# A decoder layer's prologue reordered: x and its norm ahead of the weight splits, the fusion of the cross weights moved into batch 0

## The chip, the cores and the metric

One core of one Trainium2 chip runs the whole kernel. The metric is the device time of one execution in microseconds, of which the median over several runs is taken. The core has TensorE (PE; matrix products, with a weight load, PEld, for each), VectorE (DVE), ScalarE (ACT), GpSimd (POOL), and SyncE (SP), which here issues the DMAs.

## The reference, cut to what matters

The input x has 16 batches of 256 rows of 512 numbers. One decoder layer is computed:

```
y   = layernorm(x) * ln_w + ln_b
q,k,v = y @ wq, y @ wk, y @ wv                    # 16 heads of 32
x1  = norm(2 x + softmax(q k' / sqrt(32) + causal) v @ wo)
cross: q = x1 per head @ Wq', k, v = ctx per head @ Wk', Wv'
x2  = norm(x1 + softmax(mask(q k') / sqrt(512)) v @ Wo' + bo)
experts: the 512 best rows for each of 8 experts, gelu(x W1 + b1) W2 + b2, scaled, added
out = norm(x2 + x2 + experts)
```

## The kernel before, in words

The program has two phases: attention over 16 batches (about 1290 us) and experts (the rest). Only the attention phase's beginning is changed.

**Precision by splitting.** Where a product must be close to float32 but run at the fast fp32r rate, both factors are split in a high part (a rounded copy) and a low part (the rest), and three products are added. So wq and wk are loaded raw in two halves each, four raw tiles `raws[0..3]`; ScalarE scales wq's (L786) and makes the high parts (L788), VectorE the low parts (L636). Other products (v, wo, transposes) run on plain float32, and each such matmul stands in the profile as two instructions.

**The fusion of cross weights** (`fuse_cross`) is done once. TensorE transposes the three block diagonal cross matrices (L536), ScalarE copies them out (L794), TensorE multiplies query and key matrices into one (L539) and the value matrix into the cross output weights, four matmuls (L541), and ScalarE copies the results out (L796 to L801); VectorE makes the low part of the fused matrix (L747). The results are used first in batch 1.

**Loops.** Each engine runs its own program and is synchronised with semaphores. `steps` calls `body(i)` for i from -1 to 17. A body has two halves ("slots") of 16 positions p. In the first half self attention of batch i runs, one head per position, in the second the cross attention of batch i-1; for i = -1 there is neither, and for i = 0 no cross attention. Into each position a piece of other work is put (`fill_first`, `fill_second`): for i = -1 and p = 9 and 11 the transposes of batch 0's normed x (L474, names yt0 and yt1), then the value projection v0 (L509), and in the second half q0, q1, k0, k1 (L497) for the next batch, then the output projection wo0, wo1 (L466) of this batch. Three PSUM banks named fill serve all these in a fixed order. ScalarE takes yt out with the norm's weight and bias (L863, tile xtf), GpSimd splits xtf in xt_hi and xt_lo (L948, L950).

**Norm of y.** VectorE takes statistics (L672, L674), GpSimd the inverse root (L931, L933), VectorE applies it (L679) in place in xln.

**Stacking.** q and k are laid out for the score matmuls by 32 DMAs on SP's queue (L346), first 16 for q once q1 is split, then 16 for k; each head group's scores (L411) wait for its own DMAs.

**Order at the start.** SP issues the four raw loads, then wv, wo, wox, ws, lnwb, bo, bs, then twelve small loads of the cross matrices, and only after all four low parts are made the first x (L336), as raws[0] shares its buffer xln. TensorE waits at its start (L398, L399) for the four low parts and for all weight loads. Its first work is `fuse_cross`, at p = 0 of body -1.

Of the kernel before, what the change touches and what calls it, by code (L numbers as in the profile page):

```python
# [166 lines left out]
def attention_phase(nc, io, x2_dram, acc_dram, logit_dram):  # L167
    ctx = ExitStack()
    with ctx:
# [3 lines left out]
        def sem(name):  # L173
# [49 lines left out]
        orp = ctx.enter_context(nc.psum_tensor("outT", [P, 512], F32))  # L223
        fp = [ctx.enter_context(nc.psum_tensor(f"fill{k}", [P, 512], F32)) for k in range(3)]

        ld_qk = sem("ld_qk")
        ld_w = sem("ld_w")
        consts_pool = sem("consts_pool")
        consts_dve = sem("consts_dve")
# [45 lines left out]


        raws = [t[:, :, :].rearrange("p t d -> p (t d)").rearrange("p (c n) -> p c n", c=C)
                for t in (xln, x1, x1res, x2)]
        bdturn = x2[:, 0, 0:3 * P].rearrange("p (n e) -> p n e", n=3)
        fused_wox = [hb[2], hb[3], orp, hb[0]]  # L280
        x2t = qp[0][:, :, :].bitcast(F32)
# [35 lines left out]

        @block.sync
        def _(sp):
            for n, w in enumerate(("wq", "wk")):  # L320
                for k in range(2):
                    sp.dma_start(raws[2 * n + k], io[w][:, :, k * T:(k + 1) * T]).then_inc(ld_qk, 16)
            sp.dma_start(wv[:], io["wv"]).then_inc(ld_w, 16)
            sp.dma_start(wo["self"][:], io["wo"]).then_inc(ld_w, 16)
            sp.dma_start(wo["cross"][:], io["wox"]).then_inc(ld_w, 16)
            sp.dma_start(ws[:], io["ws"]).then_inc(ld_w, 16)
            sp.dma_start(lnwb[:], io["lnwb"]).then_inc(ld_w, 16)
            sp.dma_start(bo[:], io["bo"].partition_broadcast(P)).then_inc(ld_w, 16)
            sp.dma_start(bs[:], io["bs"].rearrange("(e a) -> e a", a=1)).then_inc(ld_w, 16)
            sp.wait_ge(consts_pool, 1)  # L330
            for n in range(3):
                for j in range(HG):
                    sp.dma_start(bdraw[HD * j:HD * (j + 1), n, HD * j:HD * (j + 1)],
                                 io["wx"][:, n, :]).then_inc(ld_w, 16)
            sp.wait_ge(wsplit, 4)
            sp.dma_start(xln[:, :, :], io["x"][0].rearrange("(t p) d -> p t d", p=P)).then_inc(ld_x, 16)  # L336

            def stack(kind, i, b):
                q = (qp if kind == "self" else xt, qs[kind], (0, 1, 0, 1))
                k = (kp, ks[kind], (0, 0, 1, 1))  # L340
                for (src, dst, order), last in ((q, "q1"), (k, "k1")) if kind == "self" else ((k, "kx1"), (q, "x1t1")):
                    was_emptied(sp, i, last[:-1] + "0")
                    was_emptied(sp, i, last)
                    for g in range(HG):
                        for j, part in enumerate(order):
                            sp.dma_start(  # L346
                                dst[HD * j:HD * (j + 1), g, :, :].bitcast(F32),
                                src[part][HD * g:HD * (g + 1), :, :].bitcast(F32)).then_inc(stacked[kind][g], 16)

            def body(i):  # L350
                have = parts(i)
                if have["prep"]:
                    hold(sp, mask_done, i * TT - 1)
                    sp.dma_start(maskraw[:, :], io["mask"][i - 1, P:T]).then_inc(ld_mask, 16)
                if have["prep"]:
                    hold(sp, scored, heads_before(i, "self"))
                    stack("cross", i, i - 1)
                if has_use(i + 1, "yt1"):
                    src = io["x"][i + 2].rearrange("(t p) d -> p t d", p=P)
                    filled(sp, i, "yt1")  # L360
                    sp.dma_start(xln[:, :, :], src).then_inc(ld_x, 16)
                if have["wo"]:
                    src = io["x"][i].rearrange("(t p) d -> p t d", p=P)
                    if have["prep"]:
                        hold(sp, x1res_done, i)
                        filled(sp, i, "x1t0")
                        filled(sp, i, "x1t1")
                    sp.dma_start(x1[:, :, :], src).then_inc(ld_xres, 16)
                if have["post"]:
                    d1, d2, d3 = x2_dram[i - 2], acc_dram[i - 2], logit_dram[i - 2]  # L370
                    d1, d2 = (d.rearrange("(t p) d -> p t d", p=P) for d in (d1, d2))
                    hold(sp, done["x2"], (i - 1) * TT)
                    sp.dma_start(d1, x2[:, :, :]).then_inc(stored_x2, 16)
                    sp.dma_start(d2, x2[:, :, :]).then_inc(stored_x2, 16)
                    was_emptied(sp, i, "logit")
                    sp.dma_start(d3, logits).then_inc(stored_logits, 16)
                if have["wo"]:

                    s1, s2 = io["ctxt"][i], io["mask"][i, 0:P]
                    filled(sp, i, "vx1")  # L380
                    hold(sp, ctx_split, i)
                    sp.dma_start(ctxt[:, :, :], s1).then_inc(ld_ctx, 16)
                    hold(sp, mask_done, i * TT)
                    sp.dma_start(maskraw[:, :], s2).then_inc(ld_mask, 16)
                if have["qkv"]:
                    if have["self"]:
                        hold(sp, scored, heads_before(i, "self") + H)
                    stack("self", i, i + 1)

            steps(sp, body)  # L390
            sp.wait_ge(stored_x2, 2 * 16 * B)
            sp.wait_ge(stored_logits, 16 * B)
# [2 lines left out]
        @block.tensor  # L395
        def _(pe):
            pe.wait_ge(consts_pool, 4)
            pe.wait_ge(wsplit, 4)  # L398
            pe.wait_ge(ld_w, 16 * (7 + 3 * HG))  # L399

            def scores(i, kind, h):
                s = hb[h % HG]
# [84 lines left out]
            def projection(i, name, quarters):  # L487

                w, k = {"q": wq, "k": wk}[name[0]], int(name[1])
                ps, is_full = fill_bank(i, name, 0 in quarters)  # L490
                for m in range(2):
                    o = (2 * k + m) * P
# [9 lines left out]

            def value_projection(i, t, cs):

                ps, is_full = fill_bank(i, f"v{t}", 0 in cs)
                for c in cs:
                    if t == 0 and c % 2 == 0:
                        was_emptied(pe, i, f"yt{c // 2}")
                    last = nc.tensor.matmul(ps[:, :], xtf[:, c, t * P:(t + 1) * P], wv[:, c, :],  # L509
                                            start=c == 0, stop=c == C - 1)  # L510
                if C - 1 in cs:
                    last.then_inc(is_full, 1)
# [19 lines left out]

            def fuse_cross():

                for n in range(3):
                    last = nc.tensor.transpose(hb[0][:, n * P:(n + 1) * P], bdraw[:, n, :], ident[:])  # L536
                last.then_inc(turned, 1)
# [5 lines left out]

            def fill_first(i, p):
                have = parts(i)
                if isinstance(i, int) and i == FIRST:
                    if p == 0:
                        fuse_cross()
                    if p == 15:
                        pe.wait_ge(fused_sb, 1 + C)  # L550
                        pe.wait_ge(wsplit, 5)
                if p in (0, 1) and have["prep"]:
                    if p == 0:
                        pe.wait_ge(ctx_split, i)
# [25 lines left out]

            def fill_second(i, p):
                have = parts(i)
                if have["post"]:
                    if p == 0:
                        transpose_chunks(i, "x2t1", x2, 1)
# [44 lines left out]
        @block.vector  # L630
        def _(dve):
            nc.vector.memset(half[:], -0.5).then_inc(consts_dve, 1)
            for n in range(4):
                dve.wait_ge(wsplit_hi, n + 1)
                w, k = (wq, wk)[n // 2], n % 2
                nc.vector.tensor_tensor(w[1][:, :, k * T:(k + 1) * T], raws[n], w[0][:, :, k * T:(k + 1) * T].bitcast(F32),  # L636
# [72 lines left out]
            def fill_first(i, p):  # L709
# [16 lines left out]
                    ln_stats("y", xln, i + 1, p - 3)  # L726
                if p == 7 and have["qkv"]:
                    ln_apply("y", xln, i + 1)
                if p in (8, 11) and have["post"]:
                    t = (p - 8) // 3  # L730
                    if t == 0:
# [10 lines left out]

            def fill_second(i, p):
                have = parts(i)
                if isinstance(i, int) and i == FIRST and p == 0:
                    dve.wait_ge(wsplit_hi, 5)
                    nc.vector.tensor_tensor(bdqk[1][:], bdraw[:, 0, :], bdqk[0][:].bitcast(F32), ALU.subtract).then_inc(wsplit, 1)  # L747
                if p in (4, 7) and have["qkv"]:
# [31 lines left out]
        @block.scalar  # L780
        def _(act):
            for n in range(4):
                act.wait_ge(ld_qk, 64)
                w, k = (wq, wk)[n // 2], n % 2
                if n < 2:
                    nc.scalar.mul(raws[n], raws[n], float(HD) ** -0.5).then_inc(wscaled, 1)  # L786
# [2 lines left out]

            def fuse_cross():  # L790

                act.wait_ge(wsplit, 4)
                act.wait_ge(turned, 1)
                nc.scalar.copy(bdturn, hb[0][:, 0:3 * P].rearrange("p (n e) -> p n e", n=3)).then_inc(turned_sb, 1)  # L794
                act.wait_ge(fused, 1)
# [44 lines left out]

            def fill_first(i, p):
                have = parts(i)
                if isinstance(i, int) and i == FIRST and p == 0:
                    fuse_cross()
                if p in (1, 2) and have["prep"]:
                    if p == 1 and has_use(i - 1, "k1"):
                        all_stacked(act, "self", i + 1 if within(i, 0, B) else B)
# [7 lines left out]
                if p in (10, 12) and have["qkv"]:  # L855
                    k = (p - 10) // 2
                    name = f"yt{k}"
                    if k == 0 and has_use(i - 1, "v1"):
                        filled(act, i - 1, "v1")
                    filled(act, i, name)  # L860
                    for m in range(2):
                        c = 2 * k + m
                        last = nc.scalar.activation(xtf[:, c, :], bank(name)[:, m * T:(m + 1) * T], ACT.Identity,  # L863
# [6 lines left out]

            def fill_second(i, p):
                have = parts(i)
                if p == 0 and have["post"]:
                    whole(i, "x2t0", pair(x2t, 0), pair_bank("x2t0"))
                if p == 1 and have["qkv"]:
# [803 lines left out]
```

## Time and profile before

| | us |
|---|---|
| median of 3 runs | 2158.2 (2157.67 to 2158.58) |
| profiled execution, own time | 2161.02 |
| its span, first to last instruction | 2159.3 |
| TensorE busy | 1964.4 (91%) |
| VectorE, ScalarE, GpSimd busy | 1305.1, 1087.3, 375.7 |
| mean granted TensorE clock | 0.962 |

The profile is of one execution. A row of its timeline gives the start, the length of a run of like instructions, the engine, the line, what is written and read, and in brackets how long the engine was idle before and what ended that.

### The profile page before, as it was taken

The page shows a single profiled execution, that of the slowest core. Times are in us where ns is not written, and L with a number is a line of the kernel's source. Part 1 is how long each engine was busy: PE and PEld are TensorE (multiplying, and loading weights), DVE is VectorE, ACT ScalarE, POOL GpSimd, SP SyncE. Part 2 cuts the span into 40 slices and gives each one's busy share as a digit, 9 for nine tenths or more (in the row PEclk, how much of TensorE's full clock was granted, in tenths as well). Part 3 has the DMA queues.
Part 4 walks back from the last instruction along what each step waited for, and adds up shares of the span by engine and source line. Part 5 has one row for each costly group of instructions (what it writes and reads, how often), then busy time and mean ns, then how long its engine had stood idle before and what let it go on. Part 6 is the DMA issues. An engine that isn't in the chain of part 4 may idle for free. (4 is left out here: it accounts for less than half of the span.)

```text
span 2159.3 us, 42272 instructions
## 1 busy us (share of the span) xinstructions
PE 1964.4 (91%) x13055; PEld 1471.9 (68%) x13055; DVE 1305.1 (60%) x3558; ACT 1087.3 (50%) x3081; POOL 375.7 (17%) x476
## 2 busy tenths in 40 slices
PE   4889999999999999999999871699999999999995
PEld 3656776776677667767766440487878788787884
DVE  1357677777777776777777647544453454445466
ACT  2455666566566656665665430234444343444441
POOL 1111212122212212121221200101011020101033
PEclk9899999999999999999999985699999999999998
DMA  5366556665756665566657411233241443324284
GB/s 161 98 165 147 145 151 148 162 160 138 168 137 159 151 160 142 151 146 164 159 128 159 119 64 65 78 117 103 98 132 68 139 129 128 102 97 122 77 278 175
DMA packets 103956, 291.10 MB, mean 135 GB/s; under 512 B 22088, under 2 KB 28616, under 8 KB 95304
## 3 DMA queue, kind: packets, MB, share of 16 engines
q1 hardware_dynamic: 96648, 272.32, 45.9%
q0 software_dynamic: 7232, 17.83, 3.1%
q8 instruction: 40, 0.66, 0.1%
q14 instruction: 36, 0.29, 0.0%
HBM read 122.16 MB, written 33.69 MB: 72 GB/s over the span
## 5 line engine op out<-in xcount | busy, mean ns | idle before, releaser
L810 ACT ACTIVATE pr<-head,nmax 128x256 f32<-128x256 f32 (+1 forms) x1024 | 450.1, 452 | 145.2 <-DVE nmax L651 105.2
L427 PE MATMUL head<-ident,pr 128*128 128x128 f32 x1792 | 286.6, 277 | 20.9 <-ACT pr L810 20.6
L1540 ACT ACTIVATE h<-h,b1t 128x512 f32<-128x512 f32 x128 | 88.0, 687 | 402.6 <-PE h L1287 402.6
L1427 DVE TENSOR_TENSOR h_lo<-h,h_hi 128x512 fp32r<-128x512 f32 x128 | 88.8, 694 | 330.7 <-ACT h_hi L1544 330.7
L659 DVE COPY pt<-head 128x512 f32<-128x512 f32 (+1 forms) x320 | 202.3, 632 | 111.5 <-PE outT L443 110.5
L646 DVE CUSTOM_DVE_ANT_0 head<-head,maskb 128x256 f32<-128x256 f32 x512 | 206.8, 446 | 68.5 <-PE head L411 67.7
L427 PEld LDWEIGHTS head<-ident,pr 128*128 128x128 f32 x1792 | 201.3, 141 | 35.1 <-ACT pr L810 33.1
L810 ACT ACTIVATION_READ_ACCUMULATOR pr<-head,nmax 128x1 f32 x1024 | 212.8, 208 | 0.0
L1257 PE MATMUL y<-w_hi,h_hi 128*128 128x512 f32 x512 | 205.6, 402 | 0.5
L411 PE MATMUL head<-ks_self,qs_self 128*128 128x256 f32 x512 | 173.9, 421 | 32.2 <-DMA ks_self<-kp_lo 21.0
L1287 PE MATMUL h<-fxt_hi,w_hi 128*128 128x512 f32 x512 | 200.7, 392 | 1.4 <-DVE fxt_lo L1416 1.4
L1287 PE MATMUL h<-fxt_lo,w_hi 128*128 128x512 f32 x512 | 200.0, 391 | 0.0
L1257 PE MATMUL y<-w_hi,h_lo 128*128 128x512 f32 x512 | 199.8, 390 | 0.0
L1287 PE MATMUL h<-fxt_hi,w_lo 128*128 128x512 f32 x512 | 199.7, 390 | 0.0
L1257 PE MATMUL y<-w_lo,h_hi 128*128 128x512 f32 x512 | 199.5, 390 | 0.0
L411 PEld LDWEIGHTS head<-ks_self,qs_self 128*128 128x128 f32 x512 | 90.0, 193 | 136.3 <-issue 79.9
L939 POOL COPY rspread<-rinv 128x256 f32<-128x256 f32 x128 | 50.9, 398 | 679.8 <-DVE rinv L663 679.8
L819 ACT COPY pt<-head 128x384 f32<-128x384 f32 (+1 forms) x192 | 99.5, 518 | 70.3 <-PE head L427 69.9
L509 PE MATMUL fill<-wv,xtf 128*128 128x512 f32 x256 | 132.4, 601 | 0.0
L466 PE MATMUL fill<-wox,ot_cross 128*128 128x512 f32 x256 | 128.1, 610 | 0.9 <-DVE ot_cross L669 0.9
L411 PE MATMUL head<-ks_cross,qs_cross 128*128 128x256 f32 x512 | 122.2, 321 | 6.2 <-DMA qs_cross<-xt_lo 6.2
L466 PE MATMUL fill<-wo,ot_self 128*128 128x512 f32 x256 | 125.2, 603 | 0.0
(224 smaller groups left out, 4093.2 us busy)
## 6 DMA issues: line engine op xcount, KB each, us to landing
w1raw<-in_w SPq DMA_DIRECT2D x32, 1024.0 KB, 5.2
w2raw<-in_w SPq DMA_DIRECT2D x32, 1024.0 KB, 4.9
qs_self<-qp_hi SPq DMA_DIRECT2D x128, 128.0 KB, 2.4
qs_self<-qp_lo SPq DMA_DIRECT2D x128, 128.0 KB, 2.4
ks_self<-kp_hi SPq DMA_DIRECT2D x128, 128.0 KB, 2.4
ks_self<-kp_lo SPq DMA_DIRECT2D x128, 128.0 KB, 2.4
ks_cross<-kp_hi SPq DMA_DIRECT2D x128, 128.0 KB, 2.4
ks_cross<-kp_lo SPq DMA_DIRECT2D x128, 128.0 KB, 2.4
```

The lines of the kernel that those rows point to most:

```text
L411: last = nc.tensor.matmul(s[:, t * T:(t + 1) * T], qs[kind][:, h % HG, h // HG, t * P:(t + 1) * P], ks[kind][:, h % HG, h // HG, :], start ...
L427: last = nc.tensor.transpose(hb[h % HG][:, col:col + P], pr[h % 2][:, t * T + k * P:t * T + (k + 1) * P], ident[:])
L466: last = nc.tensor.matmul(ps[:, :], ot[kind][:, c, t * P:(t + 1) * P], w[:, c, :], start=c == 0, stop=c == C - 1)
L509: last = nc.tensor.matmul(ps[:, :], xtf[:, c, t * P:(t + 1) * P], wv[:, c, :], start=c == 0, stop=c == C - 1)
L646: last = nc.vector.tensor_tensor_reduce(out=part, in0=part, in1=maskb[:, t, :], scale=1.0, scalar=TOP, op0=ALU.add, op1=ALU.min, accum_out ...
L659: nc.vector.tensor_copy(pt[h % HG][:, 0:w], hb[h % HG][:, 0:w]).then_inc(copied[False], 1)
L810: last = nc.scalar.activation(pr[h % 2][:, t * T:t * T + w], hb[h % HG][:, t * T:t * T + w], ACT.Exp, scale=-1.0 if kind == "cross" else 1 ...
L819: nc.scalar.copy(pt[h % HG][:, 0:w], hb[h % HG][:, 0:w]).then_inc(copied[True], 1)
L1257: last = nc.tensor.matmul(yp[s][:, :], hp[k][a][:, s * P:(s + 1) * P], w2[g % 2][x][:, m, :], start=f == 0 and n == 0, stop=f == FC - 1 an ...
L1287: last = nc.tensor.matmul(hps[k][:, :], w1[g % 2][a][:, c, m * P:(m + 1) * P], xt[x][:, c, :], start=c == 0 and n == 0, stop=c == C - 1 an ...
L1427: nc.vector.tensor_tensor(hp[f % 2][1][:], h[:, :], hp[f % 2][0][:].bitcast(F32), ALU.subtract).then_inc(h_split, 1)
L1540: nc.scalar.activation(h[:, :], hps[f % 2][:, :], ACT.Gelu_apprx_tanh, bias=b1t[:, e, f:f + 1]).then_inc(gelu, 1)
```

## The change

The first x is loaded as the third DMA, each raw load has its own semaphore, lnwb and wv have one each, and TensorE's two waits at the start go; the waits stand instead at the first q, k and v projection. The raw weights lie in v_cross, x1res, ot_self and ot_cross. VectorE makes the low weight parts behind the norm of the first x. `fuse_cross` and the subtraction that belongs to it move from body -1 to position 13 of the second half of body 0.

```diff
-        ld_qk = sem("ld_qk")
+        ld_qk = [sem(f"ld_qk{n}") for n in range(4)]
+        ld_ln = sem("ld_ln")
+        ld_wv = sem("ld_wv")
@@
-                for t in (xln, x1, x1res, x2)]
+                for t in (v["cross"], x1res)] + [ot[k][:, :, :] for k in ("self", "cross")]
@@ SP
-            for n, w in enumerate(("wq", "wk")):
-                for k in range(2):
-                    sp.dma_start(raws[2 * n + k], io[w][:, :, k * T:(k + 1) * T]).then_inc(ld_qk, 16)
-            sp.dma_start(wv[:], io["wv"]).then_inc(ld_w, 16)
+            for n in range(4):
+                w, k = ("wq", "wk")[n // 2], n % 2
+                sp.dma_start(raws[n], io[w][:, :, k * T:(k + 1) * T]).then_inc(ld_qk[n], 16)
+                if n == 1:
+                    sp.dma_start(xln[:, :, :], io["x"][0].rearrange("(t p) d -> p t d", p=P)).then_inc(ld_x, 16)
+            sp.dma_start(lnwb[:], io["lnwb"]).then_inc(ld_ln, 16)
+            sp.dma_start(wv[:], io["wv"]).then_inc(ld_wv, 16)
...
-            sp.dma_start(lnwb[:], io["lnwb"]).then_inc(ld_w, 16)
...
-            sp.wait_ge(wsplit, 4)
-            sp.dma_start(xln[:, :, :], io["x"][0].rearrange("(t p) d -> p t d", p=P)).then_inc(ld_x, 16)
@@ TensorE
-            pe.wait_ge(wsplit, 4)
-            pe.wait_ge(ld_w, 16 * (7 + 3 * HG))
@@ projection
+                if isinstance(i, int) and i == FIRST and 0 in quarters:
+                    pe.wait_ge(wsplit, 2 if name[0] == "q" else 4)
@@ value_projection
+                if isinstance(i, int) and i == FIRST:
+                    pe.wait_ge(ld_wv, 16)
@@ fuse_cross
+                pe.wait_ge(ld_w, 16 * (5 + 3 * HG))
@@ fill_first, TensorE
-                if isinstance(i, int) and i == FIRST:
-                    if p == 0:
-                        fuse_cross()
-                    if p == 15:
-                        pe.wait_ge(fused_sb, 1 + C)
-                        pe.wait_ge(wsplit, 5)
@@ fill_second, TensorE
+                if isinstance(i, int) and i == 0 and p == 13:
+                    fuse_cross()
+                    pe.wait_ge(fused_sb, 1 + C)
+                    pe.wait_ge(wsplit, 5)
@@ VectorE: the low parts become low_weights(n), called in fill_first
+                if p == 8 and isinstance(i, int) and i == FIRST:
+                    for n in range(4):
+                        low_weights(n)
@@ fill_second, VectorE
-                if isinstance(i, int) and i == FIRST and p == 0:
+                if isinstance(i, int) and i == 0 and p == 13:
@@ ScalarE
-                act.wait_ge(ld_qk, 64)
+                act.wait_ge(ld_qk[n], 16)
@@ fuse_cross, ScalarE
-                act.wait_ge(wsplit, 4)
@@ fill_first, ScalarE
-                if isinstance(i, int) and i == FIRST and p == 0:
-                    fuse_cross()
...
+                    if isinstance(i, int) and i == FIRST:
+                        act.wait_ge(ld_ln, 16)
@@ fill_second, ScalarE
+                if isinstance(i, int) and i == 0 and p == 13:
+                    fuse_cross()
```

## Rows read from the trace of the kernel before

**Rows 1.** Windows: length, busy us per engine, clock, DMA share, GB/s; attention.

```profile
126.00:1290.00 1164.00, 1114.99 (x8298) 791.82 (x8296) 826.99 (x2539) 720.49 (x2562) 234.63 (x332) 0.99 0.59 146
```

**Rows 2.** Waits of 0 to 60 us: engine, line, releaser, total, times, longest.

```profile
PE head L536 <- DMA bdraw<-in_wx: 21.5, 1, 21.5
```

**Rows 3.** Timeline and tile views: loads of x and wk, norm.

```profile
18.09 0.41 SPq L336 DMA_DIRECT2D xln<-in_x  x1
...
L322 SPq DMA_DIRECT2D x1res<-in_wk x1: 630/630/630, 2.2 to 2.2; - x1
...
DMA to landing us min/median/max: 6.7/6.7/6.7
...
22.03 0.69 DVE L672 BATCH_NORM_STATS2 stats_y<-xln 128x6 f32<-128x512 f32 x1 [3.97 <-DMA xln<-in_x]
...
24.95 1.00 DVE L679 TENSOR_SCALAR xln<-xln,mv_y,rstd_y 128x512 f32<-128x512 f32 x2 [1.21 <-POOL rstd_y L933]
```

**Rows 4.** Timeline of the weight splits, and a window of the loads.

```profile
10.37 1.06 ACT L786 ACTIVATE xln<-xln 128x1024 f32<-128x1024 f32 x1 [8.29 <-DMA x<-in_wk]
...
12.54 1.23 DVE L636 TENSOR_TENSOR wq_lo<-xln,wq_hi 128x1024 fp32r<-128x1024 f32 x1 [11.61 <-ACT wq_hi L788]
...
10.00:11.00 1.00, 0.00 (x0) 0.00 (x0) 0.00 (x0) 0.63 (x1) 0.00 (x0) 1.00 1.02 434
```

**Rows 5.** Timeline of TensorE's first work: fuse and transposes.

```profile
21.55 0.87 PE L536 MATMUL head<-ident,bdraw 128*128 128x128 f32 x3 [21.55 <-DMA bdraw<-in_wx]
...
23.64 3.62 PE L541 MATMUL head<-wox,x 128*128 128x512 f32 x4
...
28.65 1.02 PE L541 MATMUL head<-wox,x 128*128 128x512 f32 x2
...
29.51 0.60 PE L474 MATMUL fill<-ident,xln 128*128 128x128 f32 x4
```

**Rows 6.** Timeline from v0 to the first q matmul.

```profile
31.96 3.60 PE L509 MATMUL fill<-wv,xtf 128*128 128x512 f32 x8
...
34.07 1.26 POOL L950 TENSOR_TENSOR xt_lo<-xtf,xt_hi 128x512 fp32r<-128x512 f32 x1
...
35.59 0.36 PE L497 MATMUL fill<-xt_hi,wq_hi 128*128 128x256 f32 x1
```

**Rows 7.** Timeline: first stacking DMA and first scores.

```profile
42.95 0.62 SPq L346 DMA_DIRECT2D qs_self<-qp_hi  x1
...
57.46 0.80 PE L411 MATMUL head<-ks_self,qs_self 128*128 128x256 f32 x2 [10.28 <-DMA ks_self<-kp_lo]
```

**Rows 8.** Timeline, end of batch 0 and batch 1's scores (h0, h1, h3).

```profile
103.93 4.45 PE L466 MATMUL fill<-wo,ot_self 128*128 128x512 f32 x10
...
112.79 1.23 SPq L346 DMA_DIRECT2D ks_self<-kp_hi  x2
...
114.54 0.80 PE L411 MATMUL head<-ks_self,qs_self 128*128 128x256 f32 x2 [6.16 <-DMA ks_self<-kp_lo]
...
118.11 1.42 PE L411 MATMUL head<-ks_self,qs_self 128*128 128x256 f32 x2
...
123.36 0.50 PE L411 MATMUL head<-ks_self,qs_self 128*128 128x256 f32 x2
```

**Rows 9.** Timeline: the end of the fuse.

```profile
29.71 0.58 ACT L799 COPY wox<-head 128x512 f32<-128x512 f32 x1 [0.27 <-PE head L541]
...
30.52 0.29 DVE L747 TENSOR_TENSOR bdqk_lo<-bdraw,bdqk_hi 128x128 fp32r<-128x128 f32 x1 [4.57 <-ACT bdqk_hi L801]
```

**Rows 10.** Windows where the granted clock (third number from the end) changes.

```profile
69.50:70.00 0.50, 0.50 (x3) 0.28 (x2) 0.50 (x3) 0.08 (x1) 0.00 (x0) 1.00 0.00 0
...
70.00:80.00 10.00, 9.38 (x92) 6.94 (x91) 8.85 (x27) 8.20 (x34) 1.68 (x4) 1.00 0.01 2
...
110.00:111.00 1.00, 0.00 (x0) 0.00 (x0) 0.00 (x0) 0.00 (x0) 0.00 (x0) 0.73 0.94 209
114.50:120.50 6.00, 5.96 (x13) 3.21 (x14) 2.03 (x6) 0.96 (x5) 0.00 (x0) 0.50 0.90 204
```

More of the change, by code:

```diff
@@ L632, in _, with low_weights @@
             nc.vector.memset(half[:], -0.5).then_inc(consts_dve, 1)
-            for n in range(4):
+            def low_weights(n):
                 dve.wait_ge(wsplit_hi, n + 1)
```

## The prediction

> **What bounds the kernel now.** I read the page first, then the list of waits for the first 60 us, then the timeline of the first 130 us on every engine, and last windows with the granted clock. The long middle and the expert phase are bound by TensorE: between 126 and 1290 us it is busy 1115 of 1164 us [rows 1]. That part is untouched by the diff and waits for nothing with a time of its own, so whatever lead batch 1 gets should be carried to the end; a prologue saving is worth its own length and no more. TensorE does nothing before 21.55 us, and the wait it sits in is for the last small load [rows 2]. From there one chain sets everything: fuse (8 half-matmuls of L541 among it), transposes of y, v0, the q and k projections, the stacking DMAs, first scores at 57.46 [rows 5 to 7].
>
> **x first.** Before, x is issued at 18.09 and its statistics start at 22.03 [rows 3]. After, x stands third in the queue. The third load before (the first half of wk) is issued at 2.2 and lands 6.7 later [rows 3], at 8.9; both are 512 KB, so I take 8.9 for x. Norm and its root then run as before: from statistics to the end of the second L679 row is 24.95 + 1.00 - 22.03 = 3.92 us [rows 3]. VectorE has nothing ahead of it (the low weight parts are now behind ln_apply) and GpSimd only its constants. So y is done at 12.9 and TensorE can transpose at 12.95, against 29.51 before [rows 5]: 16.55 us earlier. Of these, 8.0 are the fuse ahead of the transposes (29.51 - 21.55), and 8.6 TensorE's wait for loads, now for x alone.
>
> **Weights.** ScalarE no longer waits for all four raw loads: two scalings and four copies of about 1.05 us each [rows 4] run at 4.8 to 9.0 for wq and 10.4 to about 12.9 for wk, whose second half now has x before it (0.52 MB at 434 GB/s [rows 4] is 1.2 us later than its 10.4). It is free before the first y bank is full at about 13.9 (12.95 + 0.60 [rows 5] + 0.3 for the clock, below). The four subtractions on VectorE, 1.23 us each [rows 4], run from 12.9 to 17.8; q needs the first two and k all, and both projections start later than that. They cost nothing; uncovered they would be 4.9 us. wv has 0.52 MB more ahead of it; at the same rate it lands near 14, lnwb near 12.5. v0 wants wv at 16. If the small load came only with wv it would cost about 0.5 us. SP issues x earlier and passes no wait for the split any more; its next waiting instruction, the load of the second x, wants the yt1 transposes, which come earlier too. The raw buffers are first overwritten by others much later than 17.8 (v_cross in batch 1, ot_self in batch 0's attention), so no new wait.
>
> **What is late next: TensorE's clock.** Before, L541's first four take 3.62 us, a spacing of (3.62 - 1.06)/3 = 0.85 us, and the same shape in v0 takes (3.60 - 0.59)/7 = 0.43 us [rows 5, 6]: the fuse ran at the 1.2 GHz level and the fast spacing begins at about 28.65, 7.1 us after TensorE's first instruction. (The clock column shows 1.00 there; the spacing shows half.) With the fuse gone, transposes and v0 are what runs at 1.2 GHz. From the first transposes to v0 was 31.96 - 29.51 = 2.45 us [rows 5, 6]; L536's three took 0.87 where four at the high level took 0.60, so I add 0.6 for two groups: v0 starts at 16.0. Before, q starts 3.63 after v0 [rows 6]. All at the high level that gives 19.6 (the last xt_lo, by 29.51 to 35.33 plus 0.6, is there at 19.4). All eight v0 instructions at the low level add 8 x 0.42: 23.0. If the low stretch lasts 7.1 us from the first transpose, v0 speeds up at 20.05 and q starts at 21.7. There are 1.1 us gaps between the transposes, where the fuse was nearly gapless, so I take 22.5, near the upper end; before it was 35.59. **Gain carried into q: 13.1 us** (bounds 12.6 and 16.0; a low level that also caught part of q, 2 us late, gives 11.5).
>
> The Trainium skill (TensorE: Matmul & The Clock Gate, Part 1) says that the point at which the clock rises differs by some 0.5 us from run to run. The rows of one profile can't show that; by it q's start would move about 22.5 by half of that, an instruction at the low level costing 0.85 for 0.43, and the sum by 0.3.
>
> **From q to the first half of batch 0** nothing is altered: q1's end to the q stack at 42.95, then 16 q DMAs and the first k group on SP to the scores at 57.46 [rows 7]. TensorE idles 10.3 us there in both kernels. This all moves by 13.1.
>
> **The fuse in its new place.** It stands ahead of the last wo0 quarter. In times of the kernel before: wo0 starts at 103.93, ten half-matmuls take 4.45, spacing 0.43 [rows 8]. Six go ahead: fuse starts at 106.5. At the low level from its first transpose to L541 were 2.09 us (21.55 to 23.64), of which some 0.5 was clock, so 1.6; then 7 x 0.43 = 3.0, the last one 0.59 and 0.04 to ScalarE; then the copy, bdqk_hi and the subtraction, 29.71 to 30.81, 1.1 [rows 9]. Sum 6.3, TensorE goes on at 112.8. The four half-matmuls left take 1.7: 114.5. Before, TensorE idled 6.16 us until the k stack landed at 114.54 [rows 8]. So the fuse's 6.3 us lie almost wholly in that idle time: exposed 0 to 0.2, I take 0; without that cover they would cost 6.3. Behind the waiting ScalarE instructions stands only the first exponential, which needs the scores; behind the waiting VectorE instruction is add_x1, which wants wo0, itself late by the same 6.3 and needed only after the scores. SP is issuing stack DMAs then and waits for none of this. The heads' banks are unused in that half, as batch 0 has no cross attention.
>
> **What the filled hole gives.** TensorE's last instruction ended at 103.93 + 4.45 = 108.4; the microsecond from 110 to 111 has a mean clock of 0.73 [rows 10], so it fell at about 110.5, after 2.1 us of idleness, and 114.5 to 120.5 ran at 0.50 [rows 10]. With the fuse in it, the waits are 0.6 and 1.2 us long, so I expect the high level. Then h1 (118.11 before) and h2 are bound by landing, one group per 4 DMAs (1.27 a pair [rows 8]): 114.54 + 3 x 2.55 = 122.2 for h3, against 123.36 [rows 8]. Gain 1.1; bounds 0 (clock falls all the same) and 1.2. I take 1.0.
>
> **Sum.** 13.1 - 0.0 + 1.0 = 14.1 us. Profiled execution: span 2159.3, own time 2161.0; after, span 2145.2 and 2146.9. The runs' median was 2158.2, 2.8 under the profiled one; 2158.2 - 14.1 = **2144.1**.
>
> **Rivals.**
> (a) The forecast, TensorE at the low level through most of v0, fuse hidden. 2141.5 to 2146.5. Chance 0.80.
> (b) The fuse isn't hidden, because the clock falls in it. Its L541 take 0.85 each and its head 0.5 more: 6.3 + 3.4 + 0.5 = 10.2, of which 6.2 have cover. Gain 13.1 - 4.1 = 9.0: 2149.2. For: it fell after 2.1 us idle at 110.5. Against: no wait in the fuse is longer than 1.3 us. Chance 0.07.
> (c) The change doesn't bring x early: all loads share one queue and land interleaved, and x lands only with wv at about 13. 13.0 - 8.9 = 4.1 less, gain 10.0: 2148.2. In the Trainium skill (DMA: Bandwidth & Descriptors, Queues, rings and completion order) DMAs of one queue are said to complete in no promised order; that would be this case. For: the third load took 6.7 us. Against: the third landed at 8.9 [rows 3] and the fourth at 10.4, when ScalarE's wait for all four ended [rows 4], with wv issued behind them: in order of issue. Chance 0.07.
> (d) The lead is absorbed in a later stage: 2158. No wait there is against a clock of its own. Chance 0.03.
> (e) Slower: batch 0's attention doesn't get out of the low level where it did. It got out at 69.5 [rows 10], 12 us after 57.46, with gaps in between. If after the change it stays down to the end of the first half (92 before), about 20 us of TensorE work between 70 and 92 (9.4 of the first 10 [rows 10]) take twice as long, +20 against -14: 2164. It decides from the point where the low stretch lasts 14 us of TensorE work longer than before. Against: twice in the first 125 us it got up under the same load. Chance 0.03.
>
> **Numbers.** 0.2% (4.3 us) is about what a measurement of this kernel can tell from no change. Cases a to c are faster by more, 0.94; d is the same, 0.03; e slower, 0.03. The range 2140.8 to 2148.6 takes in a with another 0.7 below, for the rise at 69.5 coming earlier, and c above; b, d, e are left out (0.13), and some of a's own tails.
>
> **What would show it.** x's statistics at about 9 and the first transposes at about 13; v0's spacing 0.85 for six or seven of its eight; first q matmul at 22 to 23; first scores near 44.4; fuse at about 93.4, 6.3 us long; TensorE idle before batch 1's scores under 1 us, and the granted clock at 1.00 between 101 and 107. I am wrong if v0 waits for wv or for lnwb, if the clock falls in the fuse, or if the lead at batch 1's h3 (I say 14.1) differs from the lead at the end.

## The result, and the profile after

The changed kernel takes 2145.92 us (median of 5 runs, 2143.96 to 2148.23) against 2158.2 (5 runs, 2156.44 to 2159.42). The ratio is 0.9945, 95% interval [0.9934, 0.9956]: 12.3 us less. I had forecast 2144.1, in a range of 2140.8 to 2148.6. The profiled execution has a span of 2143.5 us and an own time of 2145.28.

The timeline of the prologue after, on the engines that matter. Columns: start, length, engine, line, tiles, and in brackets the idle time before and what ended it.

```profile
8.79 1.06 ACT L794 ACTIVATE x1res<-x1res 128x1024 f32<-128x1024 f32 x1 [2.04 <-DMA x1res<-in_wq]
10.17 0.69 DVE L677 BATCH_NORM_STATS2 stats_y<-xln 128x6 f32<-128x512 f32 x1 [9.24 <-DMA xln<-in_x]
...
14.23 1.09 PE L474 MATMUL fill<-ident,xln 128*128 128x128 f32 x4 [14.23 <-DVE xln L684]
...
16.44 2.65 POOL L957 CAST xt_hi<-xtf 128x512 fp32r<-128x512 f32 x1 [3.40 <-ACT xtf L870]
17.34 4.64 PE L513 MATMUL fill<-wv,xtf 128*128 128x512 f32 x8
...
21.07 1.26 POOL L959 TENSOR_TENSOR xt_lo<-xtf,xt_hi 128x512 fp32r<-128x512 f32 x1
22.39 0.38 PE L499 MATMUL fill<-xt_hi,wq_hi 128*128 128x256 f32 x1 [0.42 <-POOL xt_lo L959]
...
30.44 1.45 SPq L348 DMA_DIRECT2D qs_self<-qp_lo  x1
...
45.16 0.80 PE L411 MATMUL head<-ks_self,qs_self 128*128 128x256 f32 x2 [11.14 <-DMA ks_self<-kp_lo]
```

Against [rows 3, 5 to 7]: x's statistics 11.9 us earlier, the transposes 15.3, v0 14.6, q 13.2 and batch 0's first scores 12.3. From the transposes on the lead shrinks at every step. The rows show four delays. The second wq load kept ScalarE waiting until 8.79, and x landed behind it. v0 took 4.64 us where it took 3.60 [rows 6]. GpSimd's first copy of xtf took 2.65 us. The second q stacking DMA took 1.45 us to issue where its neighbours take 0.59.

The same timeline at the end of batch 0 and the start of batch 1:

```profile
94.08 0.49 PE L541 MATMUL head<-ident,bdraw 128*128 128x128 f32 x3
...
99.92 0.29 DVE L755 TENSOR_TENSOR bdqk_lo<-bdraw,bdqk_hi 128x128 fp32r<-128x128 f32 x1 [6.90 <-ACT bdqk_hi L808]
100.36 1.96 PE L466 MATMUL fill<-wo,ot_self 128*128 128x512 f32 x4 [1.29 <-DVE bdqk_lo L755]
102.16 0.51 PE L411 MATMUL head<-ks_self,qs_self 128*128 128x256 f32 x2
104.79 0.50 PE L411 MATMUL head<-ks_self,qs_self 128*128 128x256 f32 x2 [0.23 <-DMA ks_self<-kp_lo]
107.26 0.51 PE L411 MATMUL head<-ks_self,qs_self 128*128 128x256 f32 x2
111.53 0.78 PE L411 MATMUL head<-ks_self,qs_self 128*128 128x256 f32 x2 [2.60 <-DMA ks_self<-kp_lo]
```

And the busy time by engine in three stretches of after (length, PE, PEld, DVE, ACT, POOL, then clock, DMA share, GB/s):

```profile
54.00:56.00 2.00, 2.00 (x6) 0.99 (x4) 0.54 (x2) 1.30 (x5) 0.00 (x0) 0.50 0.00 0
103.00:108.00 5.00, 4.71 (x20) 2.13 (x18) 3.42 (x10) 1.83 (x8) 0.00 (x0) 1.00 0.91 207
112.00:114.50 2.50, 2.50 (x14) 2.40 (x14) 1.22 (x3) 1.55 (x6) 0.00 (x0) 0.50 0.00 0
```

The fuse takes 100.36 - 94.08 = 6.28 us where there was a hole of 6.16 [rows 8], and h0 follows without a wait. But at h3 TensorE waits 2.60 us for the last stacking DMA, and right behind that the clock is at 0.50, where in before it was back at the high level by then, as this stretch of before's shows, with its h3 at 123.36 [rows 8]:

```profile
121.00:126.00 5.00, 5.00 (x34) 3.76 (x33) 4.10 (x11) 2.79 (x11) 0.88 (x2) 1.00 0.24 56
```

The first of after's three stretches is taken up further down.

Leads over the kernel before's profile in us, each the difference of two starts of the same instruction (h5 is the sixth head's scores). "Loop" is the median over batches 5 to 13 of the attention, where the lead no longer moves, but for one step of 0.9 in e6; the median gain is against before's runs on the same chip.

| kernel | q | batch 0 h0 | batch 1 h0 | h2 | h3 | h5 | loop | median gain |
|---|---|---|---|---|---|---|---|---|
| after | 13.2 | 12.3 | 12.4 | 14.2 | 11.8 | 10.3 | 10.3 | 12.3 |
| e0_again (the same) | 13.6 | 12.8 | 14.8 | 16.6 | 14.8 | 13.2 | 11.1 | 12.3 |
| e1_x_only | -1.8 | -1.8 | -2.0 | -2.0 | -2.4 | -2.4 | -2.5 | -3.1 |
| e2_fuse_only | 1.1 | 0.2 | 2.2 | 4.1 | 1.6 | 0.0 | -0.1 | -0.1 |
| e3_fuse_gap0 | 13.5 | 12.6 | 14.7 | 15.1 | 14.8 | 14.9 | 13.7 | 13.2 |
| e4_low_spread | 13.0 | 12.3 | 12.7 | 14.6 | 12.0 | 10.7 | 12.2 | 9.7 |
| e5_loads_first | 17.5 | 16.8 | 18.9 | 20.7 | 18.3 | 16.7 | 17.0 | 16.3 |
| e6_warm_b1 | 14.7 | 14.1 | 16.2 | 18.0 | 15.5 | 15.5 | 14.6 | 13.7 |
| e8_warm_low | 13.7 | 13.3 | 14.5 | 16.4 | 15.6 | 15.6 | 17.3 | 12.3 |
| f1_loads_gap0 | 18.1 | 17.1 | 19.2 | 19.5 | 19.0 | 19.0 | 19.5 | 15.9 |
| f2_loads_warm | 17.1 | 16.4 | 18.4 | 20.3 | 18.1 | 18.1 | 18.7 | 17.5 |
| f3_loads_gap0_warm | 17.2 | 16.4 | 17.4 | 19.2 | 17.5 | 17.6 | 17.8 | 17.1 |

Before's profiled execution was 2.8 us above its median, so a lead in one pair of profiles is no gain by itself: after's lead was 10.6 us at batch 15 and 15.7 at the end, in stages that the change doesn't touch. The runs of one kernel lay 0.8 (e0) to 7.5 us (f2) apart, those of before up to 9.6, so medians within 2 or 3 us of each other rank nothing. e8 shows it best: its lead is 17.3 in the loop, its median gain after's 12.3.

### The profile page after: what moved, and what is told of

Read it like the earlier page. It is cut to its first block and busy times, and to the rows that moved or that the text cites. A ratio compares the mean times of both kernels' runs of the same rounds, so it can differ in the third digit from the quotient of the medians.

```text
span 2143.5 us, 42278 instructions
## 1 busy us (share of the span) xinstructions
PE 1956.7 (91%) x13055; PEld 1470.4 (69%) x13055; DVE 1306.9 (61%) x3558; ACT 1089.7 (51%) x3081; POOL 376.4 (18%) x476
## 5 line engine op out<-in xcount | busy, mean ns | idle before, releaser
L427 PE MATMUL head<-ident,pr 128*128 128x128 f32 x1792 | 286.5, 277 | 21.0 <-ACT pr L817 20.7
```

What stands on the lines that cost most here:

```text
L427: last = nc.tensor.transpose(hb[h % HG][:, col:col + P], pr[h % 2][:, t * T + k * P:t * T + (k + 1) * P], ident[:])
```

## The experiments

**The same kernel again, to see what recurs.** No edit.

> The changed kernel once more, nothing edited. It tells which differences between the two profiles recur. In the first profile of after, batch 1's h3 scores waited until 111.53 because the last k stacking DMA took 4.11 us to land (3.55 in before, 2.4 for its neighbours), and the clock fell there. Theory (an accident of the transfer): here the last one lands in 2.4 to 3.6 us, h3's lead over before is 13 to 14 us instead of 11.8, and the attention phase keeps 12 to 13.5 instead of 10.3. Rival (it recurs, since the change moved the mask load right behind it): 4 us again, lead at the end of attention again 10 to 11.5. Time in both: 2143 to 2148; the whole gain 11.5 to 13.5.

Measured: 2146.25 us, ratio 0.9942 [0.9929, 0.9955]. The last DMA of the k stack took 3.57 us from issue to landing, in before 3.55 and in after 4.11; its 15 neighbours took 2.35 to 2.5. So there was an accident of 0.5 us in after's first profile, and a slow last transfer that nearly every profile here has. The lead fell behind h3 here too, and the loop's lead, 11.1, is in the rival's 10 to 11.5, below the theory's 12 to 13.5.

**Each half alone.** e1 puts the fuse back:

```diff
@@ TensorE, ScalarE: fill_first
+                if isinstance(i, int) and i == FIRST and p == 0:
+                    fuse_cross()
@@ fill_second
-                if isinstance(i, int) and i == 0 and p == 13:
-                    fuse_cross()
...
```

> Half of the change: x, its norm and the weights' low parts as in after, but fuse_cross back at position 0 of body -1, ahead of the transposes. Theory (the two halves need each other; the fuse's own wait for the last small load at 21.5 holds TensorE): first TensorE instruction at 21 to 22, transposes at 29 to 30, q at 35 to 36, so 0 to 0.5 us faster than before, 2157.7 to 2158.5. Rival (early x is worth its own part, 8.6 us): 2149 to 2151.

e2 leaves the fuse in batch 0 and puts x back behind the splits:

```diff
@@ SP
-                if n == 1:
-                    sp.dma_start(xln[:, :, :], io["x"][0]...).then_inc(ld_x, 16)
...
+            sp.wait_ge(wsplit, 4)
+            sp.dma_start(xln[:, :, :], io["x"][0]...).then_inc(ld_x, 16)
@@ VectorE: low_weights(0..3) at its start, not behind the norm
```

> The other half: fuse_cross in batch 0's second half as in after, but x loaded behind the weight splits as before. Theory: x's statistics at 22.0, transposes at 26.0 (3.5 earlier than before), but v0 then runs at the low clock (3.4 us more at most), so q starts at 34 to 35.5, 0 to 1.5 earlier, plus about 1 us for the filled hole: 2156 to 2158. Rival (the fuse is worth its 8.0 us wherever x is): 2150. The sum of this one's gain and that of the kernel with x alone early should be 3 or less by the theory, 12 by the rival.

Timeline of TensorE's first work in e1, and in e2:

```profile
23.12 0.87 PE L541 MATMUL head<-ident,bdraw 128*128 128x128 f32 x3 [23.12 <-DMA bdraw<-in_wx]
...
31.31 0.60 PE L474 MATMUL fill<-ident,xln 128*128 128x128 f32 x4
```

```profile
26.64 1.09 PE L475 MATMUL fill<-ident,xln 128*128 128x128 f32 x4 [26.64 <-DVE xln L688]
...
29.75 5.26 PE L514 MATMUL fill<-wv,xtf 128*128 128x512 f32 x8
34.45 0.68 PE L500 MATMUL fill<-xt_hi,wq_hi 128*128 128x256 f32 x1
```

e1 takes 2161.57 us, 3.1 more than before (ratio 1.0013 [1.0004, 1.0022]); e2 2158.58, no difference (1.0002 [0.9993, 1.0010]). I had e1 at 2157.7 to 2158.5 and missed its sign: the small load that the fuse waits for lands 1.6 us later, 23.12 against 21.55 [rows 5]. x's 0.52 MB now stand ahead of it; at 434 GB/s [rows 4] they are 1.2 of the 1.6, an estimate. The profile shows 1.8 us lost at q and 2.5 in the loop. e2's transposes come 2.9 us earlier, but v0 takes 5.26 for 3.60 [rows 6] at the low clock, and 1.1 is left at q. The halves' gains add up to -3, together they give 12.3. The rivals, which priced each half by itself, fall: as long as one of the two gates holds TensorE, opening the other brings nothing.

**The fuse one batch earlier.**

```diff
-                if isinstance(i, int) and i == 0 and p == 13:
+                if isinstance(i, int) and i == FIRST and p == 13:
@@ VectorE, ScalarE: the same
...
```

> As after, but fuse_cross stands at position 13 of the second half of body -1, in the 10 to 11 us in which TensorE waits for batch 0's stacking DMAs, instead of one batch later. Theory (the hole of batch 0 hides it as well; what differs is where the clock stays up): q start as in after at 22.4, first scores of batch 0 at 45.2 as in after, the 6.2 us hole before batch 1's scores and the low clock after it are back, h3 of batch 1 some 1 us later: 0.5 to 1.5 us slower than after, 2146.5 to 2147.5. Rival (the fuse in batch 0 is not free, 6.3 us of it partly on the path): 1 to 3 us faster than after.

Measured: 2145.34, ratio 0.9941 [0.9929, 0.9954], not to be told from after. By the profile the hole before batch 1 is back:

```profile
99.84 0.80 PE L411 MATMUL head<-ks_self,qs_self 128*128 128x256 f32 x2 [6.21 <-DMA ks_self<-kp_lo]
```

Batch 1's h0 stands where it does in e0 (99.84 and 99.79). So the fuse costs nothing in batch 0's hole, and nothing in the one before. But neither expectation came out: h3 is no later without the filling (108.53, e0 108.60), and the loop's lead is 13.7, larger than after's. Between h3 and h5 it lost nothing (14.8, 14.9).

**Where batch 1 loses its lead.** Nine matmuls without use fill the wait for the last stack:

```diff
+                if isinstance(i, int) and i == 1 and kind == "self" and h < HG:
+                    for _ in range([0, 0, 0, 9][h]):
+                        nc.tensor.matmul(orp[:, :], wq[0][:, 0, 0:P], wq[0][:, 0, :], start=True, stop=True)
                 if h < HG:
                     pe.wait_ge(stacked[kind][h], (b + 1) * 2 * HG * 16)
```

> As after, with nine 128x512 fp32r matmuls of no use (about 2 us at the high clock) into the idle outT bank just ahead of the wait for the fourth stack group of batch 1. In both profiles of after, h3 waited 2.1 to 2.6 us for the last stacking DMA (it took 3.6 and 4.1 us to land against 2.4), the clock fell about then and the next 3.4 us ran at 1.2 GHz; the lead over before went from 14.2 and 16.6 at h2 to 10.3 and 13.2 by h5. Theory (the filled hole moves the fall of the clock to this wait): with the matmuls it stays at 1.00 from 90 to 115, the lead from h3 to h5 is kept within 0.3, the loop's lead is 1.5 to 2 us larger (12 to 13), time 2143.8 to 2144.8. Rival (the clock has no part in it, h3 to h5 are bound by landing and exponentials): no change, 2146.

The stretch behind h3 in e0 (without them):

```profile
109.50:112.50 3.00, 3.00 (x10) 1.97 (x10) 1.97 (x5) 2.41 (x10) 0.00 (x0) 0.50 0.00 0
```

The timeline of TensorE at h3 in e6, and the stretch behind it:

```profile
104.99 2.21 PE L406 MATMUL outT<-wq_hi 128*128 128x512 f32 x9
107.90 0.50 PE L414 MATMUL head<-ks_self,qs_self 128*128 128x256 f32 x2 [0.69 <-DMA ks_self<-kp_lo]
```

```profile
108.00:114.00 6.00, 6.00 (x40) 4.38 (x41) 4.86 (x13) 4.59 (x17) 0.00 (x0) 1.00 0.29 64
```

With them the clock stays at 1.00 and the lead from h3 to h5 stays at 15.5; after, e0, e2, e4 and e5, all with the fuse in batch 0 and without the matmuls, lose 1.3 to 1.6 there. That is the theory, for these two heads. e8 below has no matmuls there, but its last stack landed in 2.50 us, TensorE waited 1.00 for h3, the clock stayed at 1.00 from 104 to 114, and the lead stayed at 15.6: a short wait does what the filling does. It isn't all: h3 itself is bound by landing in either kernel (15.5 against 18.0 at h2), and e6 lost 1.3 of lead later in batch 1, where the clock fell at 120.7. Its loop's lead, 14.6 for the 12 to 13 expected, is larger chiefly because q already started 1.5 us earlier than in after: x happened to land at 8.7. 2143.98 us, ratio 0.9938 [0.9923, 0.9953]: in the expected range, but not apart from after's interval.

**GpSimd beside VectorE.**

```diff
@@ VectorE, fill_first
+                if p in (0, 5) and isinstance(i, int) and i == FIRST:
+                    low_weights(p // 5)
...
                 if p == 8 and isinstance(i, int) and i == FIRST:
-                    for n in range(4):
-                        low_weights(n)
+                    low_weights(2)
+                    low_weights(3)
```

> As after, but VectorE makes the first low part of wq ahead of the statistics of x, the second between statistics and apply, and only wk's two behind the apply, so that VectorE is done before GpSimd splits xtf. In after GpSimd's first copy took 2.65 us beside VectorE's subtractions, 0.61 without them (before), and q waited for xt_lo. Theory (the two engines hinder each other): that copy takes 0.6 to 0.8 again, xt_lo is ready 2 us earlier, q starts at 21.4 to 21.8 when v0 is done, 0.4 to 0.9 us earlier, and the time goes down by as much: 2145.2 to 2145.9. Rival (the copy is slow because of the loads landing at the same time): still 2.6 us, q at 22.0 to 22.4, no change.

```profile
10.89 0.98 POOL L942 TENSOR_SCALAR vare_y<-mv_y 128x2 f32<-128x2 f32 x1 [8.22 <-DVE mv_y L679]
...
16.07 0.61 POOL L959 CAST xt_hi<-xtf 128x512 fp32r<-128x512 f32 x1 [3.39 <-ACT xtf L872]
...
16.97 6.18 PE L513 MATMUL fill<-wv,xtf 128*128 128x512 f32 x8
22.59 0.68 PE L499 MATMUL fill<-xt_hi,wq_hi 128*128 128x256 f32 x1
```

The copy is back at 0.61 us, so it was VectorE's work that held it, not the loads, which were still landing. The gain I expected from it didn't come: v0 took 6.18 us here for after's 4.64, because the clock rose later, and q starts no earlier (22.59). That is hardly the edit's doing: in e0 the transposes and v0 start when they do here (13.87 and 16.98; here 13.87 and 16.97), and v0 took 5.39. By the excess over 3.60 and 0.42 us each, four of its eight instructions ran at the low level in e0 and six here. The edit had a price as well: GpSimd's first step of the root, 0.19 us in after, took 0.98 beside the second subtraction, and from x's statistics to the apply it took 3.7 us for 2.9. 2147.99 us, ratio 0.9956 [0.9941, 0.9970]: above the expected 2145.2 to 2145.9, and no gain over after. So what the copy alone is worth was not measured. q has two limits within a microsecond, GpSimd's split and v0.

**Both limits at once.** Besides the spread, 34 matmuls of `ident` by `ident` into hb[0] at TensorE's start.

```diff
+            for _ in range(34):
+                nc.tensor.matmul(hb[0][:, 0:P], ident[:], ident[:], start=True, stop=True)
```

> As the kernel with the low parts spread, and in addition 34 float32 128x128 matmuls of no use in TensorE's idle time from 2.8 to 14 us. Theory (v0's half-rate start was the cost of the missing fuse; with GpSimd out of the way it counts in full): transposes and v0 at full rate, v0 at 16.4 to 16.7, q at 19.8 to 20.6, 1.5 to 2 us earlier than after: 2143.8 to 2144.8. Rival (q is bound by GpSimd's split even then): q at 21.4, no more than the spread alone.

The clock of e8 around v0, columns as in the stretches before:

```profile
17.50:20.50 3.00, 3.00 (x5) 1.18 (x4) 0.00 (x0) 0.88 (x2) 2.84 (x4) 0.50 1.15 283
```

They brought the transposes to the fast rate (0.66 for 1.09) but ended at 12.7, TensorE idled 2.2 us until 14.9, and the clock fell at 17.4 in the middle of v0, which took 5.29; q at 21.9. 2145.39 us. Neither expectation was tested as meant: the matmuls should have lasted until the transposes.

**x and lnwb first.** wv goes between wq and wk, and ScalarE makes wk's high parts behind xtf, as it would otherwise stand waiting for wk.

```diff
@@ SP
+            sp.dma_start(xln[:, :, :], io["x"][0]...).then_inc(ld_x, 16)
+            sp.dma_start(lnwb[:], io["lnwb"]).then_inc(ld_ln, 16)
             for n in range(4):
...
                 if n == 1:
-                    sp.dma_start(xln[:, :, :], io["x"][0]...).then_inc(ld_x, 16)
+                    sp.dma_start(wv[:], io["wv"]).then_inc(ld_wv, 16)
...
@@ ScalarE, fill_first
+                if p == 13 and isinstance(i, int) and i == FIRST:
+                    high_weights(2)
+                    high_weights(3)
```

> As after, but x and lnwb are loaded first, wv between wq and wk, and ScalarE makes wk's high parts behind both xtf groups. Theory (x is late because two 512 KB loads in 1 KB pieces stand before it; it landed at 9.8 to 10.1 where I had said 8.9): x lands at 4.5 to 5.5, transposes at 8.5 to 9.5, v0 at 12 to 13 (bound by wv's landing or by ScalarE's work on wq), q at 17 to 18.5, that is 4 to 5 us before after's 22.0 to 22.4, and all later stages 4 us earlier: 2141 to 2142.5. Rival (v0 and q are then held by wv or by ScalarE's wq copies): q at 20 or later, 2144 to 2145.5.

x's statistics start at 4.86, transposes at 8.92, v0 at 13.60, q at 18.13: 4.3 us ahead of after, and batch 0's h0 4.5. 2141.38 us, ratio 0.9924 [0.9910, 0.9939]. v0 came 0.6 later than I had said; for the rest the theory holds.

**The parts together.** f1 has e5's and e3's edits, f2 e5's and e6's, f3 e5's and e3's with 25 matmuls ahead of h0 and nine ahead of h3.

> x and lnwb loaded first (as in the kernel that does this alone, whose q started at 18.1 and whose lead over before was 17.0 in the loop) and fuse_cross in the second half of body -1 (as in the kernel with that alone, whose loop lead was 13.7 against 10.3 and 11.1 of after). Theory (the two gains are independent, a lead at q and a shorter stretch at the low clock in batch 0): loop lead 17.5 to 19.5, 2139.5 to 2141.5. Rival (the place of the fuse only shifts where the clock falls, its 2.6 to 3.4 us were chance): loop lead 16 to 17, 2141 to 2143.

> x and lnwb loaded first, fuse in batch 0 as in after, and the nine matmuls of no use before the fourth stack group of batch 1. Theory (both gains add: 17.0 of loop lead, and the 1.6 us that were lost between h3 and h5 when the clock fell there): no loss between h3 and h5, loop lead 17.5 to 18.7, 2139.5 to 2141. Rival (a clock that doesn't fall there falls 10 us later and takes back as much): h3 to h5 kept but the loop lead 16.5 to 17.3, 2141 to 2143.

> x and lnwb first, fuse in the second half of body -1, and in batch 1 twenty-five matmuls of no use (5.5 us) in the empty hole ahead of h0's stack and nine ahead of h3's. It asks what the hole's filling with useful work was worth beside filling it with nothing. Theory (the fuse in batch 0 brought nothing but its own removal; h0 to h3 are bound by landing): h0 is at the same place as without the filling, the clock stays up to 115, loop lead 18 to 20, 2139 to 2141. Rival (the filling delays h0 or the clock is no issue): no better than the same kernel without the matmuls.

Measured: f1 2142.36, ratio 0.9923 [0.9910, 0.9936]; f2 2140.83, 0.9913 [0.9898, 0.9927]; f3 2141.22, 0.9911 [0.9898, 0.9925]. The loop's leads, 19.5, 18.7 and 17.8, are by the theories for the first two (both at the upper edge of their ranges) and a little under it for f3. f3 at h0 and h3, TensorE and SP:

```profile
89.23 6.24 PE L406 MATMUL outT<-wq_hi 128*128 128x512 f32 x25
97.16 0.50 PE L414 MATMUL head<-ks_self,qs_self 128*128 128x256 f32 x2 [1.69 <-DMA ks_self<-kp_lo]
...
103.77 2.24 PE L406 MATMUL outT<-wq_hi 128*128 128x512 f32 x9
105.85 0.40 PE L414 MATMUL head<-ks_self,qs_self 128*128 128x256 f32 x2
```

```profile
91.71 2.35 SPq L348 DMA_DIRECT2D ks_self<-kp_hi  x2
```

f3's h0 came at 97.16 where f1's came at 95.38, but the 25 matmuls were over at 95.47, and TensorE then waited 1.69 us for the stack: SP took 2.35 us to issue its first two DMAs, 1.17 in f1, and they took 3.5 and 3.6 us to land, 2.4 in most kernels. At h3 it was the nine matmuls that held TensorE: the last stack had landed at 104.86, in 2.51 us, and h3 started 1.0 later. f1's median is above its range and f3's 0.2 above its own. The intervals of f2 and f3 lie just below after's. Between e5, f1, f2 and f3 the times decide nothing.

## Why the prediction came out, point by point

**The direction and the structure: right.** Two gates in one chain, the load and the fuse, and a hole that takes the fuse. The time, 2145.9 for 2144.1, is inside the range, but the sum of 14.1 is not what happened. Terms were mis-sized against each other, one step failed, and the lead was not carried unchanged to the end; that the time came out so near is in part luck.

**x's landing, 8.9: measured 10.1** (9.0 to 10.1 in the kernels with x third, but for e6's 8.7). The term took the latency of the third load before. In after the second wq half itself took 7.2 us to land for 5.2 before, and x came 1.4 behind. The reordering need not be the cause: e2 starts with the same four loads as before, and its second and third landed at 8.5 and 10.0 where before's landed at 6.8 and 9.0; e4 and e6 start with the same loads as after, and the second landed at 6.8 and 7.1. So the term rested on one execution of a load whose landing differs by 2 us from one to the next. Why is open; e5 shows that x issued first lands at 4.8.

**The waits for weights, lnwb and wv: free, as said.** lnwb landed at 13.3 and wv at 15.6 for my 12.5 and 14; wanted at 15.4 and 17.3.

**q at 22.5: measured 22.4 and 22.0, by errors that cancel.** In after v0 started 1.3 us later than I had it (17.34 for 16.0), took 1.9 less than I had allowed, and q then waited 0.4 for xt_lo. I had v0 at the low rate for six or seven of its eight instructions. Its 4.64 us are 1.0 more than at the full rate, two or three instructions (in e0 5.39, four). GpSimd's last xt_lo, which I had ready at 19.4, came at 22.3: 2.0 by the copy beside VectorE's subtractions, the rest by the late start. In e0 the last xt_lo is ready at 21.97, and q starts at 22.02 with no idle time behind v0, so both limits meet there. I had priced those subtractions at nothing, "they cost nothing", looking only at who waits for them and not at what works beside them. (The lower bound of 11.5 that I gave there does not follow from 2 us of delay; 13.1 less 2 is 11.1. Nothing rested on it.)

**"This all moves by 13.1" to batch 0's first scores: 12.3 and 12.8.** SP's second q stacking DMA took 1.45 us to issue in after, 1.25 in e0, 1.31 in e3, 0.94 in e5 and 1.03 in f2, but 0.59 in before, e1 and e8. Why is open.

**The fuse, 6.3 us, exposed 0: right.** 6.28, and h0 by its landing (e0 against e3).

**"What the filled hole gives", 1.0: failed.** The step took h3 for bound by the clock and its stack for landing at 122.2, three paces of 2.55 behind h0. In before that stack's last DMA landed at 123.3, and h3 started at 123.36 [rows 8]: it was bound by landing all along, and no clock could move it. What the full clock did gain, at h1 and h2 (1.8 us of lead), was spent on waiting for h3, and the clock fell behind that wait, in the very stretch in which before had the high level again. The last k stacking DMA was issued 12.4 us earlier than before's (107.38 and 119.77), by just the lead at h0: the train of stacking DMAs keeps its own pace. From batch 0's h0 to the loop the lead went from 12.3 to 10.3 and from 12.8 to 11.1 instead of rising by 1. e6 shows 1.6 of it to be the clock. The kernels with the hole left empty point the same way: from batch 1's h0 to the loop the lead went from 14.7 to 13.7 in e3 and from 19.2 to 19.5 in f1, but from 12.4 to 10.3 in after and from 14.8 to 11.1 in e0. (The spread is wide: e4, with the fuse in it, lost 0.5.) So filling the hole hid the fuse, and no lead of its own shows.

**The lead carried to the end: not as forecast.** That the lead at batch 1's h3 differs from the lead at the end was one of my signs of being wrong, and it does: 11.8 at batch 1's h3, 10.3 in the loop, 15.7 at the end (e0: 14.8, 11.1, 14.8). Of the 15.7, 2.8 are before's profiled execution lying above its median and 0.6 after's lying below its own; the rest is the measured 12.3. Most of what the lead gained behind the loop it gained between 1240 and 1295 us of before's time, where after's lead went from 10.6 to 14.7. Some 70 us of it in before, and the same work in after, 248 TensorE instructions in each:

```profile
1220.00:1290.00 70.00, 51.23 (x248) 29.07 (x248) 35.94 (x107) 24.45 (x83) 6.01 (x10) 0.83 0.35 91
```

```profile
1210.00:1276.00 66.00, 47.78 (x248) 29.45 (x248) 35.68 (x109) 24.58 (x82) 6.33 (x12) 0.87 0.37 96
```

A mean clock of 0.83 over 70 us is some 24 us at the low level, 0.87 over 66 some 17. Half of the 7 us between them is about what after gained on before there. e5, with before's mean clock, went from 17.5 to 18.1; e1, e4 and f1, with the same mean clock, moved by 0.1 at most. e0, e2 and e3, whose clock was up for as long as after's, gained 3.3 to 3.8, e6 and f2 about 2. So part of a profile's lead at the end is how long the clock was low in a stage that the change doesn't touch. What decides that was not tested; I count it as the spread of executions, not as the change's.

**Rivals.** (b) and (c) did not occur: the clock was at 1.00 through the fuse, and x landed well before wv (10.1, 15.6), if late. (d): the lead does shrink, in batch 1, but by 2 to 4 us and not wholly. (e): the clock rose in batch 0 at 57.0, earlier by the lead of 12.5 than the 69.5 before; in e0, the same kernel, at 51.3.

One kernel's own executions differ there by more than I had thought. v0 took 4.64 us in after and 5.39 in e0, and the clock's rise in batch 0 lay 5.7 us apart, at 57.0 and 51.3: from 54 to 56 us after's row above has the clock at 0.50 and e0's this:

```profile
54.00:56.00 2.00, 2.00 (x15) 1.36 (x14) 1.37 (x4) 1.42 (x7) 0.00 (x0) 1.00 0.00 0
```

That is the likely source of e0's larger lead at batch 1's h0 (14.8 for 12.4). The Trainium skill (TensorE: Matmul & The Clock Gate, Part 1) has the moment of the rise vary by about 0.5 us between runs, for sustained matmul work; behind the broken work of batch 0 these two executions measured 5.7, and the measurement decides.

The loads: all seven loads whose landing the traces show landed in order of issue in after, e0 and e5. By the Trainium skill (DMA: Bandwidth & Descriptors, Queues, rings and completion order) that order is not promised; no run here shows it broken.

## What to carry to other kernels

Where two waits hold the same chain, price them together: the halves alone gave -3.1 and -0.1 us, together 12.3. Before a faster clock or engine is credited with a gain, look at whether the next instruction already stood waiting for a transfer; if it does, as before's h3 did 0.04 us behind a landing, the gain ends there, and the idle time it makes can bring the clock down behind it. Put what starts the longest chain first in the load order (x first was worth another 4 us), and look not only at who waits for a moved instruction but at what runs beside it.

## What the runs showed of the hardware that I had not expected

- A GpSimd copy of 128x512 took 2.65 us beside VectorE's 128x1024 subtractions and 0.61 without; it hit the other way too: one of VectorE's subtractions took 2.14 us for 1.22 beside GpSimd in e5, at 15.83. GpSimd's 128x2 step of the root took 0.98 us for 0.19 beside a subtraction in e4.
- In batch 1 the last of the 32 stacking DMAs took 3.4 to 4.3 us to land, the others 2.2 to 2.7, in eleven of the thirteen profiles, before among them. In e8 and f3 it took 2.5, but others of the 32 took up to 3.3 and 3.9. In batch 0 the last took 2.4 to 2.5 in every profile. Unexplained.
- SP took 2.50 us to issue the 4 KB load of lnwb behind four loads in 1 KB pieces and x, and 0.57 in before behind other loads; 1.25 in e0, the same kernel as after, 0.91 to 1.86 in the other kernels with x third.
- The clock column read 1.00 for TensorE's first work while its spacing was that of the 1.2 GHz level (v0 in e4: 6.18 us for 3.60), as for the fuse in before.
